# A windowed-attention transformer kernel: another order for the gelu in its slot, one gelu over three chunks, and a layer norm spread over three engines and five slots

### What is the reference?

```python
def shift_tokens(t):                       # half of the channels come from the token before
    a, s = jnp.split(t, 2, -1)
    s = jnp.pad(s, ((0, 0), (1, 0), (0, 0)))[:, :-1]
    return jnp.concatenate([a, s], -1)

def attn_layer(x, Wqkv, qs, ksc, Wo):      # 16 heads of 64, windows of 32 that see the window before
    q, k, v = jnp.split(x @ Wqkv, 3, -1)
    ...
    q, k = rotate(l2norm(q) * qs), rotate(l2norm(k) * ksc)
    out = local_attention(q, k, v)
    return out.transpose(0, 2, 1, 3).reshape(b, n, INNER) @ Wo

def ffn_layer(x, g, bln, W1, b1, W2, b2):  # W1: 128 x 682, W2: 341 x 128
    mu = x.mean(-1, keepdims=True)
    var = ((x - mu) ** 2).mean(-1, keepdims=True)
    xn = (x - mu) / jnp.sqrt(var + 1e-05) * g + bln
    a, gate = jnp.split(xn @ W1 + b1, 2, -1)
    return a * jax.nn.gelu(gate, approximate=False) @ W2 + b2

for i in range(6):
    x = attn_layer(shift_tokens(x), Wqkv[i], q_scale[i], k_scale[i], Wo[i]) + x
    x = ffn_layer(shift_tokens(x), ln_g[i], ln_b[i], W1[i], b1[i], W2[i], b2[i]) + x
```

### What does the change do?

- ScalarE: the three gelus of a sequence become one over `xn[:, 4:7, :]` (1536 columns, all 128 partitions), and it moves from the end of the slot of step 6 to the middle of the slot of step 8: gelu table, copy of the transposed output (`copy_ot`), gelu, first table again, and then the roots of the slot (`root_of`).
- The squares buffer `sq` moves from `xn[:, 4:6, :]` to `ln_std`, so that the three gate chunks are adjacent.
- Layer norm: VectorE subtracts in the other order, refines the root in two operations instead of three, GpSimd multiplies by it (`normalise_rows`), and ScalarE applies gain and shift in one operation a slot later (`scale_shift`, step 4). On ScalarE the layer norm's operations go before `copy_values`, except for the square of the root, which comes last.
- The gates go to steps 5 to 7, the up projections to steps 9 (two chunks, in `qk_psum`) and 10 (one), the down projection to step 11. The tail has 17 slots instead of 16.

```diff
@@ -773,13 +773,13 @@
...
         kept = v_in[:, :, :, :, :].rearrange("p a j h d -> p (a j h d)")[:, 0:B * S].rearrange("p (b s) -> p b s", b=B)
         raw = xn[:, 0:4, :].rearrange("p (k q) t -> p k q t", k=2)
-        sq = xn[:, 4:6, :]
+        sq = ln_std[:, :, :]
         rnb = norms[:, 0:4 * S].rearrange("p (k q t) -> p k q t", k=2, q=2)
...
         f_c, f_v = (ln_c[:, i, :] for i in range(2))
         f_sq, f_xn = (ln_sq[:, i, :] for i in range(2))
-        gel = (xn[:, 6, :], xn[:, 7, :], ln_std[:, 0, :])
+        gel = xn[:, 4:7, :]
         tables_n = swapped[:, 0, :, :].rearrange("p q t -> p (q t)").rearrange("p (j f d) -> p j f d", j=T, f=4)
...
@@ -892,7 +892,7 @@
...
 
         HEAD, BODY, END, AFTER = Span(0, 2 * U), Span(-U, 2 * U), Span(-U, U), Span(-U, 0)
-        AFTER_SLOTS = 16
+        AFTER_SLOTS = 17
 
...
@@ -1111,6 +1111,12 @@
...
                     alone(pool)
 
+                def normalise_rows(f):
+                    pool.wait_ge(fr_ready, f + 1)
+                    pool.wait_ge(fsq_ready, f + 1)
+                    alone(pool)
+                    pool.tensor_tensor(f_c, f_c, f_v, ALU.mult).then_inc(fn_ready, 1)
+
                 low_part(0, 0)
...
@@ -1123,6 +1129,9 @@
...
                         other_part(l, s)
                         add_parts(l, s)
+                    b = span.batch(s, 3)
+                    if b is not None:
+                        normalise_rows(l * B + b)
                     if s < 5 and span.live(0):
...
@@ -1194,18 +1203,20 @@
...
                 def root_of_variance(f):
                     act.wait_ge(fv_ready, f + 1)
-                    act.activation(f_sq, f_v, ACT.Ln).then_inc(flog_ready, 1)
+                    act.activation(f_sq, f_v, ACT.Ln, scale=4.0).then_inc(flog_ready, 1)
                     act.wait_ge(flog_ready, f + 1)
                     act.activation(f_root, f_sq, ACT.Exp, scale=-0.5).then_inc(froot_ready, 1)
+
+                def square_of_root(f):
                     act.wait_ge(froot_ready, f + 1)
-                    act.activation(f_sq, f_root, ACT.Square).then_inc(frsq_ready, 1)
-
-                def shift_scale(l, b):
+                    act.activation(f_sq, f_root, ACT.Square, scale=2.0).then_inc(frsq_ready, 1)
+
+                def scale_shift(l, b):
                     f = l * B + b
...
                     act.wait_ge(gain_in, (layer_of(l, b) + 1) * 16)
                     alone(act)
-                    act.activation(f_xn, f_c, ACT.Identity, bias=vec[:, 1:2], scale=-0.5).then_inc(xn_ready, 1)
+                    act.activation(f_xn, f_c, ACT.Identity, bias=vec[:, 1:2], scale=vec[:, 0:1]).then_inc(xn_ready, 1)
 
...
@@ -1214,54 +1225,58 @@
...
                         act.wait_ge(w2_in, (layer_of(l, b) + 1) * FFN_IN)
                         alone(act)
-                    act.activation(halves(gel[c])[0:m, :, :], spare[0:m, :, :], ACT.Identity,
+                    act.activation(halves(gel[:, c, :])[0:m, :, :], spare[0:m, :, :], ACT.Identity,
                                    bias=vec[0:m, 6 + c:7 + c]).then_inc(gate_read, 1)
...
                 def gates(f):
                     act.wait_ge(gate_read, f * 3 + 3)
-                    for c in range(3):
-                        m = FC[c]
-                        act.activation(gel[c][0:m, :], gel[c][0:m, :], ACT.Gelu).then_inc(gel_ready, 1)
-                    act.preload_act_table_set("natural_log_exp_and_others")
+                    act.activation(flat(gel), flat(gel), ACT.Gelu).then_inc(gel_ready, 1)
 
...
 
                 def slot(l, s, span):
+                    burst = span.batch(s, 8)
                     if span.live(s - 3):
...
                         squares(l, s)
                     for c in range(3):
-                        b = span.batch(s, 4 + c)
+                        b = span.batch(s, 5 + c)
                         if b is not None:
...
                     if span.live(s - 3):
                         copy_pt(l, s - 3)
+                    if burst is not None:
+                        act.preload_act_table_set("gelu_and_others")
+                        if span.live(s - 4):
+                            copy_ot(l, s - 4)
+                        gates(l * B + burst)
+                        act.preload_act_table_set("natural_log_exp_and_others")
                     if span.live(s):
                         root_of(l, s, 0)
                         root_of(l, s, 1)
-                    if span.live(s - 4):
+                    if span.live(s - 4) and burst is None:
                         copy_ot(l, s - 4)
...
                     if s % PAIRS == 1 and span.live(s) and span.live(s + 7):
                         high_part(l, s // PAIRS + 1)
-                    if span.live(s + 1):
-                        copy_values(l, s + 1)
                     b = span.batch(s, 1)
...
                     if b is not None:
                         root_of_variance(l * B + b)
-                    b = span.batch(s, 3)
+                    b = span.batch(s, 4)
                     if b is not None:
-                        shift_scale(l, b)
-                    b = span.batch(s, 6)
+                        scale_shift(l, b)
+                    if span.live(s + 1):
+                        copy_values(l, s + 1)
+                    b = span.batch(s, 2)
                     if b is not None:
-                        gates(l * B + b)
+                        square_of_root(l * B + b)
 
...
@@ -1282,11 +1297,11 @@
...
                     k = b % 2
                     since(pe, own_ready, l * U + n)
-                    for step, sem_of, count in ((8, hid_ready, 2), (9, hid_ready, 3), (10, ffn_done, 1)):
+                    for step, sem_of, count in ((9, hid_ready, 2), (10, hid_ready, 3), (11, ffn_done, 1)):
                         fb = span.batch(n - 1, step)
                         if fb is not None:
                             f = l * B + fb
-                            pe.wait_ge(sem_of, f + 1 if step == 10 else f * 3 + count)
+                            pe.wait_ge(sem_of, f + 1 if step == 11 else f * 3 + count)
                     if n < PAIRS and hp % 2 == 0:
...
@@ -1334,13 +1349,12 @@
...
                 def scores(l, n, span):
                     pe.wait_ge(qk_ready, l * U + n + 1)
-                    for step, sem_of in ((1, fc_ready), (2, fv_ready), (8, hid_ready)):
+                    for step, sem_of in ((1, fc_ready), (2, fv_ready)):
                         fb = span.batch(n + 2, step)
                         if fb is not None:
-                            f = l * B + fb
-                            pe.wait_ge(sem_of, f * 3 + 1 if step == 8 else f + 1)
+                            pe.wait_ge(sem_of, l * B + fb + 1)
                     for c in range(3):
-                        fb = span.batch(n + 2, 4 + c)
+                        fb = span.batch(n + 2, 5 + c)
                         if fb is not None:
...
@@ -1411,7 +1425,7 @@
...
                     if step == 1:
                         pe.wait_ge(fx_in, (f + 1) * LN_IN)
-                        since(pe, hid_ready, f * 3 - 2)
+                        since(pe, gate_read, f * 3)
                     else:
...
@@ -1436,21 +1450,14 @@
...
                     ins.then_inc(gate_done, 1)
 
-                def first_up(l, b, s, span):
-                    pe.wait_ge(gate_read, (l * B + b) * 3 + 3)
-                    pe.wait_ge(sub_ready, span.count(l, s - 3))
+                def up(l, b, chunks, s, span):
+                    f = l * B + b
+                    pe.wait_ge(own_ready, span.count(l, s))
+                    since(pe, hid_ready if chunks[0] else ffn_done, f * 3 + 2 if chunks[0] else f)
                     alone(pe)
-                    for h in range(2):
-                        ins = nc.tensor.matmul(spare[:, h, :], w_1[:, 0:FC[0]], halves(f_xn)[:, h, :], start=True, stop=True)
-                    ins.then_inc(up_done, 1)
-
-                def later_up(l, b, c, s, span):
-                    pe.wait_ge(own_ready, span.count(l, s))
-                    if c == 2:
-                        pe.wait_ge(hid_ready, (l * B + b) * 3 + 2)
-                    alone(pe)
-                    nc.tensor.matmul(qk_psum[0:FC[c], 0, :], w_1[:, 128 * c:128 * c + FC[c]], f_xn,
-                                     start=True, stop=True).then_inc(up_done, 1)
+                    for c in chunks:
+                        nc.tensor.matmul(qk_psum[0:FC[c], c % 2, :], w_1[:, 128 * c:128 * c + FC[c]], f_xn,
+                                         start=True, stop=True).then_inc(up_done, 1)
 
...
@@ -1460,7 +1467,7 @@
...
                     alone(pe)
                     for c in range(3):
-                        ins = nc.tensor.matmul(qk_psum[:, 0, :], w_2[0:FC[c], c, :], gel[c][0:FC[c], :],
+                        ins = nc.tensor.matmul(qk_psum[:, 0, :], w_2[0:FC[c], c, :], gel[0:FC[c], c, :],
```

(59 more changed lines are left out.)

### What did one profiled run look like?

One profiled execution on the slowest core, in us unless ns is written; L12 is line 12 of the kernel. 1 busy time (PEld: TensorE's weight loads), 2 busy tenths in 40 slices (PEclk: granted clock), 3 DMA queues, 4 the chain that ended last, 5 costly groups with the idle time before them and its releaser, 6 DMA issues.

```text
span 4310.0 us, 166378 instructions
## 1 busy us (share of the span) xinstructions
PE 3833.7 (89%) x68960; PEld 2473.8 (57%) x68960; DVE 2919.5 (68%) x4180; ACT 2893.3 (67%) x4772; POOL 2562.2 (59%) x1898
## 2 busy tenths in 40 slices
PE   4889976999999999999999999899999999999997
PEld 1344424666666666666666666666666666666664
DVE  4666634776777767676776777676777767676774
ACT  3566644767677767767676777667677777777674
POOL 2222106766677666776666776666766667766662
PEclk6799957999999999999999999999999999999998
DMA  0000004555555555555555555555555555555553
GB/s 28 2 3 3 3 20 127 162 145 150 142 166 151 150 143 143 157 153 157 143 149 145 157 151 150 148 140 155 158 150 145 144 145 158 160 148 149 143 148 97
DMA packets 329819, 548.37 MB, mean 127 GB/s; under 512 B 50000, under 2 KB 260560, under 8 KB 319440
## 3 DMA queue, kind: packets, MB, share of 16 engines
q1 hardware_dynamic: 329040, 537.34, 44.1%
HBM read 21.50 MB, written 4.19 MB: 6 GB/s over the span
## 4 chain that ended last, share of the span: by engine, by line
PE 61%; ACT 9%; DVE 9%; issue 4%; DMA 0%; POOL 0%; SPq 0%; DVEq 0%; ACTq 0%; POOLq 0%
PE s_psum L1353 8%; PE ow_psum L1406 6%; PE ov_psum L1383 6%; PE ov_psum L1331 5%; PE t_psum L1394 5%; PE t_psum L1365 4%; PE s_psum L1435 3%; PE t_psum L1318 3%; PE qk_psum L1463 3%; PE qk_psum L1296 2%; PE qk_psum L1298 2%; PE qk_psum L1297 2%; PE qk_psum L1452 2%; PE s_psum L1348 2%; PE t_psum L1320 2%
## 5 line engine op out<-in xcount | busy, mean ns | idle before, releaser
L1092 POOL TENSOR_TENSOR swapped<-swapped,rope 128x512 f32<-128x512 f32 x768 | 1116.7, 1474 | 1098.0 <-DMA swapped<-xn 1094.9
L1181 ACT ACTIVATE v_in<-t_psum 128x512 f32<-128x512 f32 x384 | 230.1, 599 | 592.1 <-PE t_psum L1320 591.0
L1548 DVE SCALAR_TENSOR_TENSOR qk_t<-norms,z 128x1024 f32<-128x1024 f32 x384 | 604.1, 1573 | 23.3 <-DMA norms<-rnx 20.9
L1098 POOL TENSOR_TENSOR z<-z,swapped 128x512 f32<-128x512 f32 x384 | 601.9, 1568 | 0.0
L1555 DVE TENSOR_REDUCE mx<-s_psum 128x8 f32<-128x512 f32 x384 | 265.2, 691 | 443.7 <-PE s_psum L1353 443.3
L1533 DVE TENSOR_TENSOR z<-qk_psum,rope 128x1024 f32<-128x1024 f32 x384 | 467.3, 1217 | 139.4 <-ACT xn L1146 138.8
L1100 POOL TENSOR_TENSOR z<-z,swapped 128x512 f32<-128x512 f32 x384 | 544.7, 1419 | 0.0
L1406 PE MATMUL ow_psum<-oT,w_o 128*128 128x512 f32 x768 | 425.3, 637 | 0.8 <-ACT oT L1176 0.8
L1146 ACT ACTIVATE xn<-qk_psum 128x1024 f32<-128x1024 f32 x384 | 390.3, 1016 | 47.9 <-PE qk_psum L1298 45.7
L1383 PEld LDWEIGHTS ov_psum<-v_sh,pT 64*32 64x32 f32 x12288 | 324.0, 107 | 158.8 <-issue 158.8
L1353 PE MATMUL s_psum<-qk_t 64*32 64x64 f32 x24576 | 390.6, 220 | 27.2 <-issue 27.2
(11 more groups left out here) (161 smaller groups left out, 8303.0 us busy)
## 6 DMA issues: line engine op xcount, KB each, us to landing
swapped<-xn SPq DMA_DIRECT2D x768, 256.0 KB
norms<-rnx SPq DMA_DIRECT2D x1536, 128.0 KB
v_sh<-v_in SPq DMA_DIRECT2D x96, 780.0 KB, 5.8
v_sh<-v_in SPq DMA_DIRECT2D x96, 195.0 KB, 5.8
stage<-in_w_qkv SPq DMA_DIRECT2D x72, 128.0 KB, 2.6
ln_x<-xres SPq DMA_DIRECT2D x48, 128.0 KB
ln_x<-xres SPq DMA_DIRECT2D x48, 127.8 KB
w_o<-in_w_o SPq DMA_DIRECT2D x12, 256.0 KB, 3.7
```

The costliest lines, as they stand in the source:

```text
L1092: pool.tensor_tensor(x, x, rope[:, q, 1, :], ALU.mult).then_inc(other_ready, 1)
L1098: pool.tensor_tensor(z[:, k, 0, :], z[:, k, 0, :], swapped[:, k, 0, :], ALU.add).then_inc(z_ready, 1)
L1548: dve.scalar_tensor_tensor(qk_t[:, k, :, WIN:WIN + S], rnb[:, k, :, :], RN_CLAMP, z[:, k, :, :], ALU.max, ALU.mult).then_inc(qk_ready, 1)
```

### How fast was the old version?

| | |
|---|---|
| time, median of 3 | 4310.32 us (4291.52 to 4318.14) |
| the profiled execution's own time | 4311.79 us |
| span of the profile | 4310.0 us, 166378 instructions |
| granted TensorE clock, mean | 0.934 |
| TensorE matmuls (PE) busy | 3833.7 us, 89% |
| VectorE (DVE) | 2919.5 us, 68% |
| ScalarE (ACT) | 2893.3 us, 67% |
| GpSimd (POOL) | 2562.2 us, 59% |
| chain that ended last | PE 61%, ACT 9%, DVE 9%, issue 4% |

### What was predicted before the run?

TensorE was taken to bound the layers, with its waits to be won. Gains of 3.1 us less 0.5 for collisions gave 2.6 us per sequence, 48 times about 125 us, near 4185, put at 4190 us, between 4120 and 4285.

### Did it help?

Change in run time: -3.6%.

The kernel after took 4155.35 us, median of 4 runs (4137.68 to 4171.56), against 4314.23 us of the kernel before beside it: a ratio of 0.9638 (95% interval 0.9583 to 0.9694). That is about 156 us less.

A forecast was written before the change was run, and what follows sets the result against it.

The forecast's parts named there:

- The sum: Whole kernel, per sequence: 3.1 us won less 0.5 for collisions is 2.6 us, 48 times about 125 us.
- The gelu slot: ScalarE's table loads and gelus, moved to the middle of a slot: about 2.3 us won per sequence of 4.3 lost.
- The wait that was left: TensorE, in front of the attention values or the sums of squares, behind late roots: 1 to 2 us estimated.
- No slowed matmuls behind the wait that is left: TensorE after the remaining 1 to 2 us wait: no slowed matmuls behind it.
- One gelu for three: ScalarE: one gelu in place of three saves the fixed cost of two, an estimated 0.2 us.
- The layer norm on ScalarE, ahead of the copied values: Layer norm operations move into ScalarE's idle time before the copied values, winning about 0.8 us per sequence.
- GpSimd's product: GpSimd, busy for 59%, takes one product per sequence, behind which nothing waits at once.
- The tail a few us longer: End of the kernel: the tail grows by a few us at most.
- 0.5 us for collisions: Taken off the 3.1 us won per sequence, as an allowance for collisions.

### Why was the prediction right, and which steps missed?

It forecast 4190 us, between 4120 and 4285 us, and the kernel took 4155 us. The largest single cause of the outcome is the one it named: at the end of its slot, the burst of two table loads and gelus on ScalarE held back the next exponential, TensorE stood 2.98 us in front of its transposes, and it then ran at half the clock for 2.9 us. With nothing but that burst moved into the middle of a slot, the kernel before took 4221 us, where it took 4306 us in runs beside it (ratio 0.982). With nothing but that undone, the kernel after took 4193 us (ratio 0.9747 to the kernel before, where the whole change has 0.9638), some 45 us more. Moving the burst gives the whole gain in clock: stretches at a granted clock of 0.50 between 700 and 4050 us add up to 223 us before, 89 us with the burst moved alone, and 89 us with the whole change.

That the number came so near is in part luck. The sum had 2.6 us per sequence for all 48. In the two profiled executions, the six periods of eight slots inside a layer fell by 3.9 us each on average (74.3 to 70.4), more than the sum, and the two around the change of layer by 1.2 us each, less than the sum; why is not shown.

Point by point:

- **The gelu slot: 2.3 us won per sequence.** Right in kind and about right in size. Per sequence, TensorE's idle time in that slot fell from 3.24 to 2.22 us. Its slowed work behind the wait cost about 1.65 us over the normal and now costs about 0.3; this is an estimate, half of TensorE's busy time at a granted clock of 0.50 in the 8 us behind these waits. Together that is some 2.4 us. The wait that was left was put at 1 to 2 us, in front of the attention values or the sums of squares; it is at both, 1.35 and 0.74 us. What the place in the slot is worth was measured twice: some 80 us when it was moved alone, some 45 to 55 us when it was undone with the rest there. It is not one number. One reason at hand, not tried by itself: in the changed kernel the slot behind the gelu also has 1.1 us of the matmuls of the layer norm's mean ahead of the transposes, which cover part of the wait.
- **No slowed matmuls behind the wait that is left.** Right in the main, too absolute: in the kernel before 36 of 44 waits of more than 1 us in this place were followed by slowed transposes or a slowed output projection, in the kernel after 7 of 46. The granted clock over the stretch from 700 to 4050 us went from 0.97 to 0.99. "TensorE: Matmul & The Clock Gate" of the Trainium skill, in its section "HAM oscillation — how this bites in real kernels", tells the same pattern of another kernel, a wait after which the next piece of work starts at the low clock. The trace of the kernel before agrees in kind, with 0.50 behind the 2.98 us; but that page of the Trainium skill has it after every wait, and here 8 of 44 waits were followed by matmuls at or near full speed.
- **One gelu for three: an estimated 0.2 us.** The size was right, 1.66 against 1.48 us, but it buys nothing: with three gelus the kernel took 4142 us. "ScalarE: Activation LUTs" of the Trainium skill, section "What ACT_TABLE_LOAD costs", gives a load about 1283 ns, and an instruction with immediate scale and bias 186 ns beside its columns, of which some 93 ns overlap with the next; two instructions fewer are by that an estimated 0.19 us. The loads of 1.28 us and the 0.18 us agree. That page of the Trainium skill adds about 1380 ns for draining the engine to every switch of tables, and the trace has no such time, so the measurement decides: in the changed kernel the gelu ends at 2350.57 us, the load runs from 2350.58 to 2351.86, and the next operation starts at 2351.88.
- **The layer norm on ScalarE, ahead of the copied values: 0.8 us.** Right for the waits in that slot: for the exponential and for the squares they fell from 1.09 to 0.13 us (means of 35 sequences away from the layers' ends). The size of the whole is harder to state: with all of the layer norm put back the kernel took 30 us more (ratio 0.9711), with only ScalarE's order put back 70 us more (0.98).
- **GpSimd's product, behind which nothing waits at once.** This holds in the changed kernel, where the first gate's matmuls wait 3.6 us for gain and shift, the next operation behind the product. It needs ScalarE's new order: with the old one and the product still on GpSimd they waited 22.6 us, and the kernel was 30 to 40 us slower than with the old order, the product on VectorE, and gain and shift a slot earlier.
- **The tail a few us longer.** From the last values' projection to the end it is 82.8 us before and 82.4 us after: nothing.
- **0.5 us for collisions.** This is the term that missed most. It was taken off the gain, 24 us (48 times 0.5), most of the 35 us between the forecast 4190 us and the measured 4155. A gain that the sum did not have stands in its place: the first gate's matmuls had waited 28.8 us for VectorE, whose three layer norm operations stood in front of the maxima of the slot, and after the change they wait 1.7 us. Moving the gates back a slot did not bring that wait back (3.2 us). The down projection, which now comes just ahead of the first gate, may be the reason; no run shows it.

The parts don't add up as independent ones: the gelu alone gives 80 us and the whole layer norm 30 us, together 110 of the 156 us. The rest lies in the new slots of gates, gelu, up and down projections, taken as one. Two kernels show it that differ in these slots, in the one gelu for three, which is worth nothing, and in which engine applies the gain: the kernel before with its gelus in mid slot (ratio 0.982) and the kernel after with the layer norm put back (0.9711), 1.1% or some 45 us apart. In the first, the gates wait 30.8 us for VectorE, in the second 1.7 us. Of the slot of the gates alone, the runs show 0.3% or nothing; the others were not moved one by one.

### What carries over to other kernels?

When a burst on a helper engine can't be shortened, look for the place in its list where the operations behind it are needed last, and count what TensorE still has to do by then; here moving 4.3 us of work by half a slot gave 1.8% in the kernel before, and less, about 1.1%, with the rest of the change there. Look at the durations of the matmuls behind a wait, not only at the wait: the faster matmuls were nearly half of the gain here (69 us of busy time beside 84 us of idle time). And an operation handed to another engine and a later slot can turn from gain to loss with its place in the list of the engine that reads it, so undo such a change as a whole and in its parts.

### What did the runs show of the hardware?

A wait of TensorE of 2.31 us was followed by a stretch at a granted clock of 0.50 in some slots and at 1.00 in others of the same kernel. With the gelu at the end of its slot in the changed kernel, 26 of 44 waits in this place (all but one of 2.2 to 2.3 us) were followed by slowed matmuls; in the kernel before, with waits of mostly 2.9 to 3.2 us, 36 of 44; and in the kernel after, where the waits are mostly 1.2 to 1.6 us, 7 of 46. What a wait costs is thus a mean over slots where the clock fell and slots where it didn't, and shortening one can give more than its length.

The first part of the program, the same code in all, differs between executions by more than some of these effects: ScalarE's first squares of the layer norm start at 795.8 us in the profiled execution of the kernel after and at 775.9 us in that with the gelu at the slot's end, with the same order there, with a granted clock over the first 690 us of 0.79 and 0.83. TensorE's first transposes of the six layers start at 704.2 and 704.3 us in the profiled executions of the kernel before and after, so these two spans can be compared, and at 680.0 to 694.5 us in the other six, where periods of the repeated part compare better than spans.
